# Attention and the gated layer in one loop of a four-layer graph network

## The chip, the cores and the metric

The kernel runs on one core of a Trainium2 chip. Its time is the device time of one launch in microseconds (us), the median of three runs. The profile comes from one further execution. Engines are named as in the profile: PE (TensorE matmul), PEld (its weight load), DVE (VectorE), ACT (ScalarE), POOL (GpSimd), SP (SyncE, which here only issues DMAs). PE writes to PSUM, which has eight banks; DVE and ACT read it, POOL does not.

## The reference

64 graphs of 128 nodes with 256 features each (x is 64 x 128 x 256, float32) and one 128 x 128 adjacency matrix go through four residual layers. Each first normalises and clips.

```python
h = jnp.maximum(_layernorm(x, axis=-1), 0.0)
x = x + _L0_gnn_ref(h, ..., adj)          # graph attention, one head
h = jnp.maximum(_layernorm(x, axis=-1), 0.0)
x = x + _L1_gnn_ref(h, adj, ...)          # attention, 8 heads of 32
h = jnp.maximum(_layernorm(x, axis=-1), 0.0)
x = x + _L2_gnn_ref(h, adj, adj, ...)     # gated layer, 3 steps
h = jnp.maximum(_layernorm(x, axis=-1), 0.0)
x = x + _L3_gnn_ref(h, adj, ...)          # adj @ h @ W + bias
```

The two layers that the change concerns:

```python
# attention
q, k, v = (x @ W + b).reshape(b, n, 8, 32)            # each with its own W and b
scores = einsum('bqhd,bkhd->bhqk', q, k) / sqrt(32) + (1 - adj) * -1e9
out = einsum('bhqk,bkhd->bqhd', softmax(scores), v).reshape(b, n, d) @ Wo + bo
# gated layer
h = x
for _ in range(3):
    av = concat(in_mat @ h, out_mat @ h)
    z = sigmoid(lin(av, w3) + lin(h, u3)); r = sigmoid(lin(av, w4) + lin(h, u3))
    hv = tanh(lin(av, w5) + lin(r * h, u5))
    h = (1 - z) * h + z * hv
```

## The kernel before, in words

The whole of x stays in SBUF. Work goes in 16 groups of four graphs (512 token columns, two chunks of 128 features). Four functions run one after another, and each engine has its own instruction list in each: `gat_layer`, `attention_layer`, `gated_layer`, `conv_layer`. Every matmul operand is split into a high and a low float16 part, and `product` (line 60) adds three products, so a product of two 256-feature operands takes six matmuls. A pair of evictions follows each result: ACT writes the high part, and DVE or POOL subtracts it from the full value to get the low part. The order of the work on each engine is the written order of its `body`; engines meet only at semaphores.

`attention_layer` works graph by graph, with the stages of several graphs and the projections of the next group interleaved. A graph's scores take eight matmuls (line 958) on stacks of 96 rows (three parts of a 32-feature head) that SP has copied together by 24 DMAs a group (line 703). DVE masks and takes the maximum (lines 738, 744), POOL subtracts it (798), ACT takes the exponential (877), PE turns the probabilities (944), ACT and DVE split them (854, 750), PE mixes them with v, whose 33rd column of ones gives the row sum, DVE divides (773, 777), PE turns the result (968), and after another split comes the output product.

`gated_layer` works in slots: one step t of one group. Two groups (streams) alternate, so that step t of one stream stands between steps t-1 and t of the other. In a slot PE does the neighbours' sum into `gru_a_ps`, the product of h into `gru_gate_ps`, the two gates from it, then the candidate's two products into `gru_mix_ps`. Between them ACT and DVE split a, take r, form r times h, split that, take z. After the candidate, ACT takes the tanh (1316), DVE forms the new h (1168, 1199, 1175), ACT and POOL split it (1285, 1242), and SP turns it with four DMA transposes (1112) for the neighbours' sum two slots later. 48 slots in all. A group that has ended is turned back by PE (1389) and added to x (1162). PSUM is used by three pairs of banks.

## Time and profile before

| | us |
|---|---|
| median of three runs (1489.76 to 1489.99) | 1489.79 |
| the profiled execution's own time | 1489.17 |
| its span | 1487.4 |
| constants and graph attention, 0 to 247.71 | 247.7 |
| attention layer, 247.71 to 660.88 | 413.2 |
| gated layer, 660.88 to 1376.80 | 715.9 |
| last layer, 1376.80 to 1487.40 | 110.6 |

The span runs from the first to the last instruction; some 1.8 us of the time lie around it. The page's list of costliest groups is headed by the gated layer's matmuls. A matmul's mean is its latency: the next one starts before it has ended, so what PE needs for a run of matmuls is read from the starts of successive rows of the timeline.

### The profile page before, as it was taken

The page shows a single profiled execution, that of the slowest core. Times are in us where ns is not written, and L with a number is a line of the kernel's source. Part 1 is how long each engine was busy: PE and PEld are TensorE (multiplying, and loading weights), DVE is VectorE, ACT ScalarE, POOL GpSimd, SP SyncE. Part 2 cuts the span into 40 slices and gives each one's busy share as a digit, 9 for nine tenths or more (in the row PEclk, how much of TensorE's full clock was granted, in tenths as well). Part 3 has the DMA queues.
Part 4 walks back from the last instruction along what each step waited for, and adds up shares of the span by engine and source line. Part 5 has one row for each costly group of instructions (what it writes and reads, how often), then busy time and mean ns, then how long its engine had stood idle before and what let it go on. Part 6 is the DMA issues. An engine that isn't in the chain of part 4 may idle for free. (4 is left out here: it accounts for less than half of the span.)

```text
span 1487.4 us, 30065 instructions
## 1 busy us (share of the span) xinstructions
PE 1266.8 (85%) x10150; PEld 803.0 (54%) x10150; DVE 1138.7 (77%) x2198; ACT 893.5 (60%) x1611; POOL 694.8 (47%) x747
## 2 busy tenths in 40 slices
PE   0776774688989989859999999999999999999476
PEld 0555652467767676644454555545455555554465
DVE  6788984398898988876776777778676777865897
ACT  1676763688888888744545545454544545454574
POOL 3365765689999999842212121221212122110585
PEclk9998997899999999979999999999999999999799
DMA  4420000323223232201211212121211111120022
GB/s 143 132 71 0 0 1 1 75 66 76 66 61 78 58 76 62 67 6 38 43 33 40 38 34 42 28 42 28 42 32 39 36 34 37 34 41 17 29 99 99
DMA packets 156457, 72.29 MB, mean 49 GB/s; under 512 B 111472, under 2 KB 156272, under 8 KB 156400
## 3 DMA queue, kind: packets, MB, share of 16 engines
q1 hardware_dynamic: 156400, 71.56, 20.2%
q8 instruction: 32, 0.52, 0.2%
q14 instruction: 25, 0.20, 0.0%
HBM read 12.79 MB, written 8.39 MB: 14 GB/s over the span
## 5 line engine op out<-in xcount | busy, mean ns | idle before, releaser
L60 PE MATMUL gru_gate_ps<-gru_aT,w_split 128*128 128x512 f16 x1152 | 256.5, 379 | 0.0
L60 PEld LDWEIGHTS gru_gate_ps<-gru_aT,w_split 128*128 128x128 f16 x1152 | 112.7, 98 | 135.9
L1242 POOL TENSOR_TENSOR gru_hT<-gru_h,gru_hT 128x512 f16<-128x512 f32 x64 | 73.9, 1155 | 239.0 <-ACT gru_hT L1285 239.0
L1316 ACT ACTIVATE gru_new<-gru_mix_ps,bias_h 128x512 f32<-128x512 f32 x96 | 66.0, 687 | 194.9 <-PE gru_mix_ps L60 194.9
L1188 DVE SCALAR_TENSOR_TENSOR gru_r<-gru_r,gru_h 128x512 f32<-128x512 f32 x96 | 68.2, 711 | 111.6 <-ACT gru_r L1292 111.6
L798 POOL TENSOR_TENSOR att_score<-att_score,att_row_max 128x512 f32<-128x512 f32 x128 | 133.1, 1042 | 41.8 <-DVE att_row_max L744 41.7
L1249 POOL TENSOR_TENSOR gru_h<-gru_hT 128x512 f32<-128x512 f16 x32 | 44.4, 1408 | 217.1 <-DMA gru_hT<-gru_rows 217.1
L60 PE MATMUL gru_gate_ps<-gru_hT,w_split 128*128 128x512 f16 x576 | 133.0, 381 | 0.5 <-DMA gru_hT<-gru_rows 0.5
L60 PE MATMUL gru_mix_ps<-gru_aT,w_split 128*128 128x512 f16 x576 | 132.1, 379 | 0.0
L60 PE MATMUL gru_mix_ps<-gru_rh,w_split 128*128 128x512 f16 x576 | 132.1, 379 | 0.0
L1168 DVE SCALAR_TENSOR_TENSOR gru_new<-gru_z,gru_new 128x512 f32<-128x512 f32 x96 | 66.1, 688 | 78.8 <-ACT gru_new L1316 78.8
L1292 ACT ACTIVATE gru_r<-gru_gate_ps,bias_r 128x512 f32<-128x512 f32 x96 | 66.0, 687 | 80.0 <-PE gru_gate_ps L60 80.0
L750 DVE TENSOR_TENSOR att_probT<-att_probT_ps,att_probT 128x512 f16<-128x512 f32 x128 | 82.2, 683 | 29.0 <-ACT att_probT L854 28.1
L60 PE MATMUL att_front_ps<-att_hT,w_split 128*128 128x512 f16 x384 | 97.2, 392 | 7.3 <-DVE att_hT L762 3.1
L877 ACT ACTIVATE att_prob<-att_score 128x512 f32<-128x512 f32 x128 | 84.3, 659 | 25.4 <-POOL att_score L798 23.6
L1175 DVE SCALAR_TENSOR_TENSOR gru_h<-gru_new,gru_kept 128x512 f32<-128x512 f32 x96 | 97.1, 1012 | 1.7
L60 PEld LDWEIGHTS gru_mix_ps<-gru_rh,w_split 128*128 128x128 f16 x576 | 56.3, 98 | 68.0
L60 PEld LDWEIGHTS gru_mix_ps<-gru_aT,w_split 128*128 128x128 f16 x576 | 56.3, 98 | 64.6
L738 DVE SCALAR_TENSOR_TENSOR att_score<-att_score_ps,mask_bias 128x512 f32<-128x512 f32 x128 | 83.0, 681 | 7.6 <-PE att_score_ps L958 7.6
L1199 DVE SCALAR_TENSOR_TENSOR gru_kept<-gru_z,gru_h 128x512 f32<-128x512 f32 x96 | 87.0, 946 | 0.0
L60 PEld LDWEIGHTS gru_gate_ps<-gru_hT,w_split 128*128 128x128 f16 x576 | 54.5, 98 | 58.0 <-issue 1.1
L60 PE MATMUL gru_a_ps<-adjT,gru_rows 128*128 128x128 f16 x1152 | 73.4, 221 | 12.2 <-DVE gru_rows L1153 12.2
(158 smaller groups left out, 3023.3 us busy)
## 6 DMA issues: line engine op xcount, KB each, us to landing
att_stack_q<-att_qT SPq DMA_DIRECT2D x192, 64.0 KB, 2.0
att_stack_k<-att_kT SPq DMA_DIRECT2D x192, 64.0 KB, 2.0
x_res<-in_x SPq DMA_DIRECT2D x16, 512.0 KB, 3.6
out<-x_res SPq DMA_DIRECT2D x16, 512.0 KB, 2.9
raw_weights<-in_weights SPq DMA_DIRECT2D x1, 3328.0 KB, 15.1
gru_rows<-gru_hT SPq DMA_TRANSPOSE x128, 2.4
gru_hT<-gru_rows SPq DMA_TRANSPOSE x64, 2.4
rows<-in_rows SPq DMA_DIRECT2D x1, 512.0 KB, 4.2
```

The lines of the kernel that those rows point to most:

```text
L60: last = pe.matmul(out, stationary(a, c), moving(b, c), start=start and c == 0 and n == 0, stop=stop and c == chunks - 1 and n == len(PART ...
L738: dve.scalar_tensor_tensor(score[b % 2][:, half(h), :], score_ps[:, half(h), :], scale, k.mask_bias[:].broadcast_to([P, 4, NODES]), ALU.mu ...
L750: dve.tensor_tensor(probT[:, LO, half(h), :], probT_ps[:, half(h), :], probT[:, HI, half(h), :], ALU.subtract).then_inc(probT_lo, 1)
L798: pool.tensor_tensor(score[b % 2][:, half(h), :], score[b % 2][:, half(h), :], row_max[:, b % 2, half(h), :].broadcast_to([P, 4, NODES]), ...
L877: act.activation(prob[(b - 1) % 2][:, half(h), :], score[(b - 1) % 2][:, half(h), :], ACT.Exp).then_inc(prob_ready, 1)
L1168: dve.scalar_tensor_tensor(new[:, c, :], z[:, c, :], 1.0, new[:, c, :], ALU.add, ALU.mult).then_inc(scaled, 1)
L1175: dve.scalar_tensor_tensor(s.st.h[(s.t + 1) % 2][:, c, :], new[:, c, :], 2.0 ** s.t, kept[:, c, :], ALU.mult, ALU.subtract).then_inc(h_rea ...
L1188: dve.scalar_tensor_tensor(r[:, c, :], r[:, c, :], 1.0, h[:, c, :], ALU.add, ALU.mult).then_inc(rh_full, 1)
L1199: dve.scalar_tensor_tensor(kept[:, c, :], z[:, c, :], 1.0, h[:, c, :], ALU.subtract, ALU.mult).then_inc(kept_ready, 1)
L1242: pool.tensor_tensor(s.st.hT[:, LO, c, :], s.st.h[(s.t + 1) % 2][:, c, :], s.st.hT[:, HI, c, :], ALU.subtract).then_inc(h_lo, 1)
L1292: act.activation(r[:, c, :], gate_ps[:, c, :], ACT.Tanh, scale=scale, bias=k.bias_r[:, c:c + 1]).then_inc(r_ready, 1)
L1316: act.activation(new[:, c, :], mix_ps[:, c, :], ACT.Tanh, scale=0.5 ** s.t, bias=k.bias_h[:, c:c + 1]).then_inc(new_ready, 1)
```

## The change

The attention layer and the gated layer become one function, `attention_and_gates`, with one loop over groups. A body at group g holds three gated steps (slot 0: step 1 of group g-1, slot 1: step 0 of group g, slot 2: step 2 of group g-1) and, around them, attention work of later groups: the scores of the four graphs of group g+2, the mixing of two graphs of g+1 and two of g+2, the output product of four graphs of g+1, the projections of g+3 and the normalisation of g+4. The loop runs from g = -4 to g = 17, so that all parts exist together for g = 1 to 11 and, but for the normalisation, 12.

Besides: the gated layer's `a` and candidate share one pair of banks, the gates another, and the attention shares the last four (`mid_side_ps`). The scores are 24 matmuls of 32 rows at four row positions, without stacks. The mask and the row's extreme are one DVE operation for each head, with a scale of its own sign, and ACT's exponential takes the extreme as its bias, so POOL's subtraction goes. Probabilities, the mixed result and the normalised rows are turned by DMA transposes on SP instead of PE. The new h is (z+1)/2 times (candidate - h), plus h: POOL forms the difference, DVE does four operations of 512 columns for it instead of six, and POOL takes the low part of r times h from DVE. k.mask_bias is scaled by sqrt(32) in the constants.

The diff, cut to its core (`At` and `Graph` only hold indices; the helpers not shown have the operations of before with other operands):

```diff
-def attention_layer(nc, sem, dram, k):
-        score_ps = ps("score_ps", [P, HEADS, NODES])
-        probT_ps = ps("probT_ps", [P, HEADS, NODES])
-        mix_ps = ps("mix_ps", [P, HEADS, HEAD + 1])
-        out_ps = ps("out_ps", [P, FEATURES])
-        front_ps = ps("front_ps", [P, CHUNKS, TOKENS])
...
-def gated_layer(nc, sem, dram, k):
-        a_ps = ps("a_ps", [P, CHUNKS, TOKENS])
-        gate_ps = ps("gate_ps", [P, CHUNKS, TOKENS])
-        mix_ps = ps("mix_ps", [P, CHUNKS, TOKENS])
...
+def attention_and_gates(nc, sem, dram, k):
...
+        a_ps = ps("a_ps", [P, CHUNKS, TOKENS])
+        gate_ps = ps("gate_ps", [P, CHUNKS, TOKENS])
+        side_ps = ps("side_ps", [P, 4, TOKENS])
+        mix_ps = side_ps[:, 0, 0:HEADS * (HEAD + 1)].rearrange("p (h e) -> p h e", h=HEADS)
+        out_ps = side_ps[:, 1, 0:FEATURES]
+        front_ps = side_ps[:, 2:4, :]
...
+            def __init__(self, g, slot):
+                self.group = g.shift(0 if slot == 1 else -1)
+                self.t = (1, 0, 2)[slot]
+                self.n = g.index * 3 + (slot - 2)
...
+            def mixing(self, i):
+                at, b = ((self.late, 2), (self.late, 3), (self.now, 0), (self.now, 1))[i]
+                return Graph(at, b) if at else None
+            for d in range(-4, 2):
+                body(Body(0, d))
+            with eng.Fori(1, (GROUPS - 4) // 2) as pairs:
+                body(Body(pairs, 0))
+                body(Body(pairs, 1))
+            for d in range(GROUPS - 4, GROUPS + 2):
+                body(Body(0, d))
...
+            def body(now):
+                if now.scored_last():
+                    turn_prob(now.scored_last())
+                if now.start:
+                    st = streams[now.g.parity]
+                    if now.vacated:
+                        sp.wait_ge(r_sum, now.vacated.n * CHUNKS + 1)
+                        settle(sp, s)
+                    turn_norm(gru, now.start, st.rows, st.hT, st.hT_in)
+                if now.mixing(0):
+                    turn_mixed(now.mixing(0))
+                if now.scored(0):
+                    turn_prob(now.scored(0))
+                if now.before[1]:
+                    turn_state(now.before[1])
+                if now.mixing(1):
+                    turn_mixed(now.mixing(1))
+                    turn_prob(now.scored(1))
+                if now.mixing(2):
+                    turn_mixed(now.mixing(2))
+                if now.before[2]:
+                    turn_state(now.before[2])
+                if now.norm:
+                    if now.norm.from_group(1):
+                        sp.wait_ge(v_ready, now.norm.index * 2)
+                        settle(sp, s)
+                    turn_norm(att, now.norm, att_rows, att_hT, att_hT_in)
+                if now.scored(2):
+                    turn_prob(now.scored(2))
+                if now.mixing(3):
+                    turn_mixed(now.mixing(3))
...
+            def renew(step):
+                for c in range(CHUNKS):
+                    dve.wait_ge(change_ready, step.n * CHUNKS + c + 1)
+                    dve.wait_ge(z_ready, step.n * CHUNKS + c + 1)
+                    dve.scalar_tensor_tensor(new[:, c, :], z[:, c, :], 1.0, new[:, c, :], ALU.add,
+                                             ALU.mult).then_inc(gated_ready, 1)
+                for c in range(CHUNKS):
+                    dve.wait_ge(gated_ready, step.n * CHUNKS + c + 1)
+                    dve.scalar_tensor_tensor(step.st.h[:, c, :], new[:, c, :], 0.5, step.st.h[:, c, :],
+                                             ALU.mult, ALU.add).then_inc(h_ready, 1)
...
+                for i in range(4):
+                    last = dve.tensor_tensor_reduce(score[x.parity][:, 4 * h + i, :], side_ps[:, i, nodes(h)],
+                                                    k.mask_bias[:, 0, :], -scale, FAR, ALU.add, ALU.min,
+                                                    row_min[:, x.parity, 4 * h + i:4 * h + i + 1])
+                last.then_inc(masked, 1)
...
+            def body(now):
+                step, before = now.steps[0], now.before[0]
+                if step:
+                    a_low(step)
+                if before:
+                    renew(before)
+                if now.scored(0):
+                    mask(now.scored(0), 0)
+                    mask(now.scored(0), 1)
+                if now.start:
+                    dve.wait_ge(att.rows_hi, (now.norm.index if now.norm else GROUPS) * CHUNKS)
+                    normalise(gru, now.start)
+                if step:
+                    reset(step)
+                if now.start:
+                    rows_low(gru, now.start, streams[now.g.parity].rows)
+                if now.ended:
+                    finish(now.ended)
+                others(now, 0)
+                if now.front:
+                    project_low(now.front, q_hi, q_lo, qT, k.bias_q)
+                renorm(now, 0)
...
+                if now.scored(1):
+                    mask(now.scored(1), 1)
+                if before:
+                    renew(before)
+                others(now, 1)
+                if now.front:
+                    project_low(now.front, k_hi, k_lo, kT, k.bias_k)
+                if step:
+                    reset(step)
...
+                if step:
+                    reset(step)
+                if now.norm:
+                    if now.norm.from_group(4):
+                        dve.wait_ge(gru.rows_hi, (now.norm.index - 3) * CHUNKS)
+                    normalise(att, now.norm)
+                others(now, 3)
+                if now.norm:
+                    rows_low(att, now.norm, att_rows)
+                renorm(now, 3)
+                if now.late:
+                    moments(gru, now.late)
...
+            def change(step):
+                for c in range(CHUNKS):
+                    pool.wait_ge(new_ready, step.n * CHUNKS + c + 1)
+                    pool.tensor_tensor(new[:, c, :], new[:, c, :], step.st.h[:, c, :], ALU.subtract).then_inc(change_ready, 1)
...
+            def exponential(x, h):
+                act.wait_ge(masked, x.n * 2 + h + 1)
+                for i in range(4 * h, 4 * h + 4):
+                    last = act.activation(score[x.parity][:, i, :], score[x.parity][:, i, :], ACT.Exp, scale=-1.0,
+                                          bias=row_min[:, x.parity, i:i + 1])
+                last.then_inc(exp_ready, 1)
...
+                if now.scored(1):
+                    exponential(now.scored(1), 0)
+                if before:
+                    h_high(before)
+                if now.scored(1):
+                    exponential(now.scored(1), 1)
+                if now.front:
+                    project_high(now.front, k_ready, k_hi, kT, k.bias_k)
+                if now.mixing(1):
+                    mixed_high(now.mixing(1))
+                if step:
+                    reset(step)
+                    rh_high(step)
...
+                if now.scored(3):
+                    exponential(now.scored(3), 0)
+                if step:
+                    update(step)
+                if now.scored(3):
+                    exponential(now.scored(3), 1)
+                if now.norm:
+                    if now.norm.from_group(1):
+                        act.wait_ge(att_hT_in, now.norm.index * HT_DMAS)
+                    rows_high(att, now.norm, att_rows)
+                if now.scored(3):
+                    prob_high(now.scored(3))
+                if now.mixing(3):
+                    mixed_high(now.mixing(3))
...
+            def neighbours(step):
+                st = step.st
+                if step.t == 0:
+                    pe.wait_ge(gru.rows_hi, (step.group.index + 1) * CHUNKS)
+                    pe.wait_ge(gru.rows_lo, (step.group.index + 1) * CHUNKS)
+                for c in range(CHUNKS):
+                    if step.after_first:
+                        pe.wait_ge(new_ready, step.n * CHUNKS - CHUNKS + c + 1)
+                    if step.t > 0:
+                        pe.wait_ge(st.rows_in[c], step.turns * 32)
...
+                if i > 0 and now.front:
+                    pe.wait_ge((q_lo, k_lo, v_lo)[i - 1], (now.front.index + 1) * CHUNKS)
+                if x.after(3):
+                    pe.wait_ge(mixed_ready, x.at.index * GROUP + (i - 2))
+                if x.after(5):
+                    pe.wait_ge(x_ready, x.at.index * GROUP + (i - 4))
+                if x.after(1):
+                    pe.wait_ge(masked, x.n * 2)
+                j = x.at.parity
+                for c in range(CHUNKS):
+                    for m, (a, b) in enumerate(PARTS):
+                        for q in range(4):
+                            lanes = slice(q * HEAD, (q + 1) * HEAD)
+                            last = pe.matmul(side_ps[:, q, nodes(c)], qT[j][lanes, a, c, nodes(x.b)],
+                                             kT[j][lanes, b, c, nodes(x.b)], start=m == 0, stop=m == len(PARTS) - 1,
+                                             tile_position=(q * HEAD, 0))
+                last.then_inc(scores_ready, 1)
...
+            def others(now, i):
+                if now.scored(i):
+                    pe.wait_ge(masked, (now.scored(i).n + 1) * 2)
+                if now.mixing(i):
+                    mix_graph(now.mixing(i))
+                if now.closing(i):
+                    project_out(now.closing(i))
+                f = now.front
+                if f and i == 0:
+                    pe.wait_ge(att_hT_in, (f.index + 1) * HT_DMAS)
+                    if f.from_group(1):
+                        pe.wait_ge(v_lo, f.index * CHUNKS)
+                    project(f, "q", q_ready)
+                if f and i == 1:
+                    pe.wait_ge(q_lo, (f.index + 1) * CHUNKS)
+                    project(f, "k", k_ready)
+                if f and i == 2:
+                    pe.wait_ge(k_lo, (f.index + 1) * CHUNKS)
+                    project_v(f)
+                    def side(p):
+                        if p % 2 == 0 and p < 8 and now.scored(p // 2):
+                            score_graph(now, p // 2)
+                        if p % 2 == 1:
+                            others(now, p // 2)
+                    if step:
+                        neighbours(step)
+                        gate_from_h(step)
+                    side(slot * 3)
+                    if step:
+                        gates_from_a(step)
+                    if ended:
+                        turn(ended, now.vacated)
+                    side(slot * 3 + 1)
+                    if step:
+                        candidate(step, ended)
+                    side(slot * 3 + 2)
```

PE, the gated layer before: one slot (`gru_a_ps` the neighbours' sum, `gru_gate_ps` the gates, `gru_mix_ps` the candidate).

```order
L60 MATMUL gru_a_ps<-adjT,gru_rows 128x128 x24
L60 MATMUL gru_gate_ps<-gru_hT,w_split 128x512 x12
L60 MATMUL gru_gate_ps<-gru_aT,w_split 128x512 x24
L60 MATMUL gru_mix_ps<-gru_aT,w_split 128x512 x12
L60 MATMUL gru_mix_ps<-gru_rh,w_split 128x512 x12
```

PE after: slot 1 of a body (`mid_side_ps` is all of the attention's PSUM: mixing 128x33, output product 128x256 x6, k projection 128x512 x12, scores on row tiles, v projection 128x256 x24).

```order
L61 MATMUL mid_a_ps<-adjT,mid_rows 128x128 x24
L61 MATMUL mid_gate_ps<-mid_hT,w_split 128x512 x12
L61 MATMUL mid_side_ps<-mid_v,mid_probT 128x33 x24
L61 MATMUL mid_side_ps<-w_split,mid_mixedT 128x256 x6
L61 MATMUL mid_side_ps<-mid_att_hT,w_split 128x512 x12
L61 MATMUL mid_gate_ps<-mid_aT,w_split 128x512 x24
L1382 MATMUL mid_side_ps<-mid_kT,mid_qT 128x128 x24
L61 MATMUL mid_a_ps<-mid_aT,w_split 128x512 x12
L61 MATMUL mid_a_ps<-mid_rh,w_split 128x512 x12
L61 MATMUL mid_side_ps<-mid_v,mid_probT 128x33 x24
L61 MATMUL mid_side_ps<-w_split,mid_mixedT 128x256 x6
L61 MATMUL mid_side_ps<-w_split,mid_att_hT 128x256 x24
```

Attention work stands in three places of the slot, and the candidate's products go to `mid_a_ps`, into which the next slot's neighbours' sum is written too.

ACT, the gated layer before: from one slot's split of a to the next one's.

```order
L1279 CAST gru_aT<-gru_a_ps 128x512 x2
L1285 CAST gru_hT<-gru_h_0 128x512 x2
L1292 ACTIVATE gru_r<-gru_gate_ps,bias_r 128x512 x2
L1297 CAST gru_rh<-gru_r 128x512 x2
L1301 ACTIVATE gru_z<-gru_gate_ps,bias_z 128x512 x2
L1316 ACTIVATE gru_new<-gru_mix_ps,bias_h 128x512 x2
```

ACT after: the same stretch in slot 1 of a body.

```order
L1150 ACTIVATE mid_new<-mid_a_ps,bias_h 128x512 x2
L1155 CAST mid_aT<-mid_a_ps 128x512 x2
L1196 ACTIVATE mid_score<-mid_score,mid_row_min 128x128 x4
L1160 CAST mid_hT<-mid_h 128x512 x2
L1196 ACTIVATE mid_score<-mid_score,mid_row_min 128x128 x4
L1184 ACTIVATE mid_kT<-mid_side_ps,bias_k 128x512 x2
L1212 CAST mid_mixed_split<-mid_mixed 128x256
L1165 ACTIVATE mid_r<-mid_gate_ps,bias_r 128x512 x2
L1171 CAST mid_rh<-mid_r 128x512 x2
```

Between the split of a and the tanh of r (L1165) now stand the exponentials, the split of h, the high part of k and the split of a mixed result.

ACT after: the end of slot 2 and the candidate's tanh (L1150) that follows.

```order
L1196 ACTIVATE mid_score<-mid_score,mid_row_min 128x128 x4
L1178 ACTIVATE mid_z<-mid_gate_ps,bias_z 128x512 x2
L1194 REGISTER_ALU
L1196 ACTIVATE mid_score<-mid_score,mid_row_min 128x128 x4
L1290 ISA
L1141 ISA
L1143 ACTIVATE mid_att_rows<-mid_normed 128x512 x2
L1205 CAST mid_prob<-mid_score 128x512 x2
L1212 CAST mid_mixed_split<-mid_mixed 128x256
L1150 ACTIVATE mid_new<-mid_a_ps,bias_h 128x512 x2
```

The tanh stood right behind z before; now four further groups stand between.

## Rows read from the trace of the kernel before

**Rows 1.** The page, busy time, share of the span and instructions of each engine.

```profile
PE 1266.8 (85%) x10150; PEld 803.0 (54%) x10150; DVE 1138.7 (77%) x2198; ACT 893.5 (60%) x1611; POOL 694.8 (47%) x747
```

**Rows 2.** Windows of attention and gated layer: span, engines' busy time, clock, DMA.

```profile
core 0: us, PE busy (x) PEld busy (x) DVE busy (x) ACT busy (x) POOL busy (x), PEclk, DMA share, GB/s
247.71:660.88 413.17, 348.16 (x3968) 265.36 (x3968) 338.25 (x741) 328.88 (x672) 348.24 (x416) 0.95 0.26 62
660.88:1376.80 715.92, 702.70 (x4160) 361.76 (x4160) 513.01 (x832) 352.88 (x576) 137.76 (x128) 0.99 0.18 36
```

**Rows 3.** Timeline of PE, one slot of the gated layer: start, duration, instructions.

```profile
1023.25 1.50 PE L60 MATMUL gru_a_ps<-adjT,gru_rows 128*128 128x128 f16 x24
1024.59 2.75 PE L60 MATMUL gru_gate_ps<-gru_hT,w_split 128*128 128x512 f16 x12
1027.18 5.34 PE L60 MATMUL gru_gate_ps<-gru_aT,w_split 128*128 128x512 f16 x24
1032.36 1.04 PE L1389 MATMUL gru_a_ps<-identity,gru_h 128*128 128x128 f32 x8
1033.24 2.75 PE L60 MATMUL gru_mix_ps<-gru_aT,w_split 128*128 128x512 f16 x12
1035.83 2.75 PE L60 MATMUL gru_mix_ps<-gru_rh,w_split 128*128 128x512 f16 x12
1038.42 1.50 PE L60 MATMUL gru_a_ps<-adjT,gru_rows 128*128 128x128 f16 x24
```

**Rows 4.** Timeline of PE late in the attention layer.

```profile
640.85 0.76 PE L60 MATMUL att_mix_ps<-att_v,att_probT 128*128 128x33 f16 x24 [0.80 <-issue]
641.46 0.82 PE L60 MATMUL att_out_ps<-w_split,att_mixedT 128*128 128x256 f16 x6
642.11 1.77 PE L944 MATMUL att_probT_ps<-identity,att_prob 128*128 128x128 f32 x8
643.68 1.06 PE L958 MATMUL att_score_ps<-att_stack_k,att_stack_q 96*128 96x128 f16 x8
```

**Rows 5.** Timeline of PE at the attention layer's start: q, k, v.

```profile
257.27 4.07 PE L60 MATMUL att_front_ps<-att_hT,w_split 128*128 128x512 f16 x12 [1.42 <-DVE att_hT L762]
262.70 2.76 PE L60 MATMUL att_front_ps<-att_hT,w_split 128*128 128x512 f16 x12 [1.36 <-ACT att_q_full L892]
266.82 2.79 PE L60 MATMUL att_front_ps<-w_split,att_hT 128*128 128x256 f16 x24 [1.36 <-ACT att_k_full L892]
```

**Rows 6.** DVE groups by line: count, busy, mean ns of one.

```profile
L1180 DVE TENSOR_TENSOR gru_aT<-gru_a_ps,gru_aT 128x512 f16<-128x512 f32 x96 | 61.8, 684 | 1.6 <-ACT gru_aT L1279 1.6
L777 DVE TENSOR_TENSOR att_mixed<-att_mix_ps,att_inv_sum 128x256 f32<-128x256 f32 x64 | 27.2, 425 | 3.3
```

**Rows 7.** Timeline of DVE and POOL around one new h.

```profile
1053.06 0.69 DVE L1175 SCALAR_TENSOR_TENSOR gru_h<-gru_new,gru_kept 128x512 f32<-128x512 f32 x1
...
1055.43 1.15 POOL L1242 TENSOR_TENSOR gru_hT<-gru_h,gru_hT 128x512 f16<-128x512 f32 x1 [10.70 <-ACT gru_hT L1285]
...
1055.47 1.66 DVE L1175 SCALAR_TENSOR_TENSOR gru_h<-gru_new,gru_kept 128x512 f32<-128x512 f32 x1
```

**Rows 8.** ACT groups by line.

```profile
L1292 ACT ACTIVATE gru_r<-gru_gate_ps,bias_r 128x512 f32<-128x512 f32 x96 | 66.0, 687 | 80.0 <-PE gru_gate_ps L60 80.0
L1297 ACT CAST gru_rh<-gru_r 128x512 f16<-128x512 f32 x96 | 58.9, 613 | 12.9 <-DVE gru_r L1188 12.8
L848 ACT COPY att_out_copy<-att_out_ps 128x256 f32<-128x256 f32 x64 | 24.1, 377 | 11.9 <-PE att_out_ps L60 11.7
```

**Rows 9.** POOL groups by line.

```profile
L1242 POOL TENSOR_TENSOR gru_hT<-gru_h,gru_hT 128x512 f16<-128x512 f32 x64 | 73.9, 1155 | 239.0 <-ACT gru_hT L1285 239.0
L798 POOL TENSOR_TENSOR att_score<-att_score,att_row_max 128x512 f32<-128x512 f32 x128 | 133.1, 1042 | 41.8 <-DVE att_row_max L744 41.7
```

**Rows 10.** The transposes of line 1112 on SP's queue: duration ns, and landing.

```profile
L1112 SPq DMA_TRANSPOSE gru_rows<-gru_hT x128: 1188/1192/2247, 691.2 to 1351.9; - x128
...
DMA to landing us min/median/max: 2.4/2.4/4.0
```

**Rows 11.** Waits of the gated layer: who for whom, total us, times, longest.

```profile
PEld gru_a_ps L60 <- DVE gru_rows L1153: 12.7, 1, 12.7
```

**Rows 12.** Timeline at the gated layer's start: statistics, the two streams' transposes.

```profile
660.88 1.41 DVE L1133 BATCH_NORM_STATS2 gru_stats<-x_res 128x6 f32<-128x256 f32 x4 [3.15 <-PEq L569]
...
666.38 12.29 SPq L1103 DMA_TRANSPOSE gru_hT<-gru_rows  x8
```

1115 lines of the change are left out of this document (490 added, 625 removed).

## The prediction

> **What bounds the kernel now.** First the page's busy shares [rows 1]: PE is busiest with 85%, yet that mixes four layers. So the second view is the windows of the two layers that change [rows 2]. In the gated layer PE is busy 702.7 of 715.9 us at clock 0.99: PE is its bound, and the only long wait for the weight load is the first one, 12.7 us [rows 11]. In the attention layer PE (348), POOL (348), DVE (338) and ACT (329) are all near 80% of 413.2 us: no engine bounds it alone, chains between them do. In the gated layer POOL is busy 137.8 us and ACT 352.9, so there is room beside PE. The reader should see the aim of the merge in this: 413 us of mixed work against a layer in which only PE is full.
>
> The mid part runs from 247.71 to 1376.80, 1129.1 us. Nothing outside it is touched but one constant. The profiled execution took 1489.17 us, its span 1487.4, so 1.8 lie around it; it is 0.6 below the median of 1489.79, which I add at the end.
>
> **The floor that PE sets after the change.** From starts of successive rows [rows 3]: neighbours 1.34, h product 2.59, gates 5.18, candidate 2.59 + 2.59, together 14.29 us a slot, and 0.88 for turning an ended group back. Three slots and one turn: 43.75 us a body. Attention adds, a body: four mixings of 0.61 and four output products of 0.65 [rows 4], 5.0; projections of q and k at some 2.6 each and v at 2.7 [rows 5], less the last matmul's latency of 0.1 to 0.2, 7.9; and four scores. 24 small matmuls on row tiles are not in the trace. Nearest row from above: the neighbours' 24 pairs of 128 columns, 1.34 us [rows 3]; from below: the old eight with 96 rows, which began at 643.68 with the next work 0.6 to 0.85 us behind, so a fourfold overlap would give about 0.4. I take 1.0, nearer the row with the same count: 4.0 a body. Sum 60.7 us; all 16 groups 971 us. Gone from PE are the turning of the probabilities, of which 1.77 us is one graph's row [rows 4] and 1.04 the undisturbed pace, and of mixed results and normalised rows: some 6.2 us a group, 100 us in all.
>
> On the scores a page pulls the other way. The row says that 24 weight loads with matmuls of 128 columns take 1.34 us [rows 3]. The Trainium skill (TensorE: Matmul & The Clock Gate, LDWEIGHTS) says that a load's time goes by its columns and not by its rows, so loads of 32 rows save nothing; the same page (Packing small matmuls) has row tiles overlap, 3.07 times faster with 512 columns. By the first, 1.34 a graph, by the second 0.44: a body at 62.1 or 58.5, so +16 or -27 us over 12 bodies. No run here shows which yet; neither decides the sign.
>
> **The other engines, a body.** From durations of one operation: a DVE operation on 512 columns 0.64 back to back (0.68 alone), on 256 0.42 [rows 6].
> - DVE: three steps of eight operations, 15.1; 32 masks with a second small operation that reads the minimum out. Not in the trace: bounds 0.16 (a quarter of 0.64) and 0.425 (the 256 row), I take 0.35 since every pair has two fixed costs: 11.2; two normalisations 8.9; low parts of q, k, v 3.9; finish, additions, mixed results 5.5. Sum 44.6.
> - ACT: 12 operations of 0.61 to 0.69 and their like a step, 19.1; h 2.5; 32 exponentials of 128 columns, bounds 0.26 (the 613 and 377 rows extrapolated to 128) and 0.52, I take 0.35: 11.2; the rest 12.7 [rows 8]. Sum 45.5.
> - POOL: 20 operations of 1.155 and six of 1.04, and smaller ones [rows 9]. Sum 37.6.
> - SP: 40 transposes of 1.19 on its queue [rows 10], 47.6, each landing 2.4 or more after issue. Before, this line had 128 in all, 8 a group.
>
> No engine reaches 60.7, so PE stays the floor. But all queues are at 60 to 80% and in a fixed order, and PSUM is shared, so what counts is which queue is late at each of PE's waits. Three places:
>
> *Slot 0, x_done.* From the end of the low part of a, DVE has renew 2.5, mask 2.8, normalise 1.4, reset 1.3, rows_low 1.3, finish 1.3 and about 2 of port waits (below), 12.6 us, before PE may put the candidate into `a_ps`. PE has in that time 1.0 + 1.0 + 5.2 + 0.9 + 3.9 = 12.0. Stall about 1.
>
> *Slot 1, r.* From the end of the neighbours' sum: split of a 1.5, DVE half a mask 1.4 and renew 3.4 (ACT sits at the split of h for it), then ACT 1.3 + 1.4 + 1.3 + 0.4 + 0.7 until the first r: 11.4. PE comes to z after 2.6 + 3.9 + 2.6 = 9.1. Stall about 2.3; in the kernel before, ACT had nothing between and PE never waited there. The mask before the mixing costs 0.3 more.
>
> *Slot 2 and its end.* `a` behind the v split and the minimum of the fourth graph behind renew and two sets of statistics: 1.8. Then ACT has, from the high part of r times h, 1.4 + 1.3 + 1.4 + 1.2 + 1.2 + 0.4 = 6.9 us and the tanh's 0.7; PE needs the tanh 4.5 us after that point, since the next neighbours' sum goes into the same banks. Stall 3.1. Before, the candidate had its own banks and the tanh stood right behind z.
>
> Together 8.5, and some ten more semaphore hops of 0.1 on the path: 9.3. A full body takes **70 us**. What hides the small edits: the low part of r times h on POOL costs 0.5 more a chunk, under 2.6 us of PE's product from a and others; first_state and bias sit in POOL's idle third.
>
> *The port.* A new h took 0.69 us alone, and 1.66 when it began 0.04 us after a POOL operation of 1.15 [rows 7]: it ended 0.5 us after that one. The Trainium skill (SBUF — State Buffer, Who interferes with whom) says that a DVE operation with two SBUF inputs and a POOL operation that reads SBUF exclude each other for their whole length. The trace agrees. By that rule all 22 such DVE operations of a body are exposed, +0.97 each at most, 21 us; without it none. I have taken 4 to 5 of these us on the path, since POOL is busy little over half the time and most of them fall into waits.
>
> **Filling and draining.** The first bodies have little or nothing of the gated layer beside them, and scores, mask and projections share one set of banks, so they run in series. g = -4: statistics to SP 5.5 and four transposes with landing 6.5, from [rows 12] (660.88 to 666.38, and half of 12.29): 12. g = -3: three projections at 4.07, 2.8, 2.8, each with 1.6 of two evictions behind it, and 12 of the next normalisation: 27. g = -2: four times score 1, mask 2.8, projection 2.6, evictions 1.7, and the normalisation: 36. g = -1: 41, with the output products. g = 0: 50, with one step. Sum 166. At the end g = 13 to 16 and the last turn: 57, 48, 45, 43: 193, in which the last step waits some 8 us for its own predecessor. The 12 full bodies: 840.
>
> Mid part 166 + 840 + 193 = 1199 against 1129.1: +70. Span 1557.3, time 1559.1, on the median's scale **1560 us**, 4.7% slower. PE's 971 us would have been 158 below 1129; 111 go to the stalls of 12 bodies, 117 to filling and draining.
>
> **Rivals.**
> *PE stays full (faster).* The stalls at the three places come from my guesses for masks and exponentials; if those cost their lower bounds, DVE has 6 and ACT 3 us less a body and places one and three vanish. For it speaks that no engine's sum passes 46 of 60.7, and that in the gated layer PE waited for nothing. Body 62, filling and draining 350: 1094, -35, time 1455.
> *Break-even.* Body 64.2 with my filling gives 1129: 1490.
> *SP's queue decides.* 40 transposes and their 36 waits come to 50 us; the four of the normalisation stand ahead of two sets of probabilities and of the four that the next first step needs, and begin only when ACT has written its last rows, so some 20 us of issue follow in one piece. For it speaks the row of 1.19; against it, that my walk lands them 3 us before use. Once they are 3 us later they decide: body 75, time 1620.
> *The port decides (slower).* If most of the 22 meet POOL, DVE has 66 us and its waits: body 78, time 1655.
> *The change doesn't overlap as it says.* If the attention's work in a slot were simply added to the slots, a body would be 43.8 + 25.8 (413.2 / 16) = 69.6, the same as my forecast; the trace would tell by PE's gaps, which would be long and few.
>
> **How the numbers follow.** Forecast, body 66 to 74, time 1511 to 1608: 0.49. PE full: 0.28. Break-even: 0.06. SP: 0.08. Port: 0.09. The range of 8 in 10 takes in the likelier halves of the outer cases: 1450 to 1650; the likeliest case's own is 1511 to 1608. Within 0.2% (3 us), about what a measurement of this kernel can tell from no change: 0.03. Faster: 0.28 and a part of break-even, 0.30. Slower: 0.67.
>
> **What would show it.** PE's loop period in the new trace: 60 to 62 or about 70. PE's idle time ahead of the third and fourth product of `mid_gate_ps` (waiting for ACT's r), ahead of `mid_a_ps` in slot 0 (for DVE's x_res) and ahead of the neighbours' sum (for ACT's `mid_new`): about 2, 1 and 3 us a body. DVE's mask pair near 0.35 and its new h between 0.69 and 1.66. The first gated step about 130 us after 247.7. Wrong it is if PE is busy over 95% in the loop, if the transposes are issued in less than 1.19, or if filling and draining take far from 359 us.

## The result, and the profile after

The changed kernel takes 1598.28 us (median of four runs, 1589.42 to 1602.02) against 1489.89 for the kernel before on the same chip: ratio 1.0704, 95% interval 1.0647 to 1.0761. It is 7.0% slower where 4.7% was forecast, inside the range. The profiled execution has a span of 1596.4 us. The page's first part, to be laid beside [rows 1]:

```profile
PE 1225.9 (77%) x10406; PEld 713.5 (45%) x10406; DVE 1050.9 (66%) x2806; ACT 872.9 (55%) x1771; POOL 848.1 (53%) x779
```

PE is busy 41 us less than before, and the span is 109 us longer. Where PE idles is read from the windows of the mid part, cut at the start of the first body with three steps and at the end of the twelfth (columns as in [rows 2]):

```profile
247.70:430.80 183.10, 84.47 (x852) 46.56 (x853) 85.97 (x336) 72.19 (x173) 54.43 (x56) 0.71 0.27 53
430.80:1281.90 851.10, 744.25 (x6282) 397.76 (x6280) 576.00 (x1625) 492.87 (x1058) 483.82 (x431) 0.97 0.37 68
1281.90:1487.50 205.60, 181.49 (x1253) 94.58 (x1251) 99.61 (x221) 95.91 (x177) 103.28 (x92) 0.96 0.23 45
```

PE idles 98.6 us in the fill, 106.9 in the twelve bodies and 24.1 in the drain, 229.6 in all. Before, it idled 65.0 us in the attention layer and 13.2 in the gated one [rows 2], 78.2 in all. So the merge pays 151 us of new idle time for 41 us less of busy time. The busy time also holds what a lower clock cost: the second experiment below has the same matmuls, and there PE is busy 982.1 us in the same three parts, where it was 1050.9 before and is 1010.2 here. The merge thus removed 69 us of PE work, and 28 of them went to the lower clock.

| | forecast | measured |
|---|---|---|
| fill, to the first body with three steps | 166 | 183.1 |
| twelve bodies | 840 | 851.1 (70.9 each) |
| drain | 193 | 205.6 |
| mid part | 1199 | 1239.8 |

One body on PE (timeline, columns as in [rows 3]):

```profile
575.79 1.51 PE L61 MATMUL mid_a_ps<-adjT,mid_rows 128*128 128x128 f16 x24 [1.77 <-ACT mid_new L1150]
...
579.83 0.51 PE L1382 MATMUL mid_side_ps<-mid_kT,mid_qT 32*128 32x128 f16 x24
580.27 5.35 PE L61 MATMUL mid_gate_ps<-mid_aT,w_split 128*128 128x512 f16 x24
...
587.31 0.76 PE L61 MATMUL mid_side_ps<-mid_v,mid_probT 128*128 128x33 f16 x24 [0.81 <-DVE mid_row_min L918]
...
592.02 2.76 PE L61 MATMUL mid_a_ps<-mid_aT,w_split 128*128 128x512 f16 x12 [0.70 <-DVE x_res L907]
...
600.54 2.76 PE L61 MATMUL mid_gate_ps<-mid_hT,w_split 128*128 128x512 f16 x12 [1.27 <-DMA mid_hT<-mid_rows]
...
613.46 4.06 PE L61 MATMUL mid_gate_ps<-mid_aT,w_split 128*128 128x512 f16 x12 [3.72 <-ACT mid_r L1165]
...
634.71 2.76 PE L61 MATMUL mid_gate_ps<-mid_aT,w_split 128*128 128x512 f16 x12 [0.43 <-ACT mid_r L1165]
...
645.94 1.23 PE L61 MATMUL mid_a_ps<-adjT,mid_rows 128*128 128x128 f16 x19 [1.80 <-ACT mid_new L1150]
```

Behind the first row stand six short gaps, 8.7 us, five of them below 2. The largest stands in slot 1, and the product behind it took 4.06 us where its like take 2.76: after the 3.72 us wait the granted clock was 0.69 in the window 610.8 to 615.8 and 0.50, the lower level of 1.2 GHz, from 613.46 to 615.00. Those 1.3 us are lost too. Over ten bodies (527.2 to 1236.6) the view of waits sums up PE (us in total, times, longest):

```profile
PE mid_gate_ps L61 <- ACT mid_r L1165: 35.8, 20, 3.8
PE mid_gate_ps L61 <- DMA mid_hT<-mid_rows: 20.1, 10, 3.6
PE mid_a_ps L61 <- ACT mid_new L1150: 18.7, 10, 2.8
PE mid_a_ps L61 <- DVE x_res L907: 6.1, 9, 0.9
PE mid_side_ps L61 <- DVE mid_row_min L918: 4.7, 6, 0.8
```

Who makes r late in slot 1 takes the other engines' timelines. SP first, then POOL, DVE and ACT:

```profile
578.78 5.54 SPq L793 DMA_TRANSPOSE mid_probT<-mid_prob  x4
584.51 2.46 SPq L804 DMA_TRANSPOSE mid_mixedT<-mid_mixed_split  x2
587.24 5.19 SPq L793 DMA_TRANSPOSE mid_probT<-mid_prob  x4
592.79 5.18 SPq L772 DMA_TRANSPOSE mid_hT<-mid_rows  x4
```

```profile
595.65 0.67 POOL L1082 TENSOR_TENSOR mid_mixed_split<-mid_mixed,mid_mixed_split 128x256 f16<-128x256 f32 x1 [2.74 <-ACT mid_mixed_split L1212]
600.56 2.26 POOL L1063 TENSOR_TENSOR mid_h<-mid_hT 128x512 f32<-128x512 f16 x2 [4.24 <-DMA mid_hT<-mid_rows]
602.78 2.50 POOL L1043 TENSOR_TENSOR mid_new<-mid_new,mid_h 128x512 f32<-128x512 f32 x2
605.23 3.17 POOL L1076 TENSOR_TENSOR mid_prob<-mid_score,mid_prob 128x512 f16<-128x512 f32 x2
```

```profile
604.09 3.30 DVE L895 SCALAR_TENSOR_TENSOR mid_new<-mid_z,mid_new 128x512 f32<-128x512 f32 x2 [2.64 <-POOL mid_new L1043]
607.31 2.24 DVE L899 SCALAR_TENSOR_TENSOR mid_h<-mid_new,mid_h 128x512 f32<-128x512 f32 x2
```

```profile
608.99 1.22 ACT L1160 CAST mid_hT<-mid_h 128x512 f16<-128x512 f32 x2 [7.92 <-DVE mid_h L899]
610.11 1.27 ACT L1196 ACTIVATE mid_score<-mid_score,mid_row_min 128x128 f32<-128x128 f32 x4
611.29 1.24 ACT L1184 ACTIVATE mid_kT<-mid_side_ps,bias_k 128x512 f16<-128x512 f32 x2
612.43 0.39 ACT L1212 CAST mid_mixed_split<-mid_mixed 128x256 f16<-128x256 f32 x1
612.72 1.26 ACT L1165 ACTIVATE mid_r<-mid_gate_ps,bias_r 128x512 f32<-128x512 f32 x2
```

On SP, 578.78 are graph 2's probabilities, 587.24 graph 3's, and 592.79 the new group's normalised rows. The low parts of these rows were written by 590.8 (DVE, line 874: 589.49 and 1.28), the high parts before, but SP had four transposes of probabilities ahead of them and reached them at 592.79. They landed at 600.5. POOL stood 4.24 us at the first state of the next group, which needs them, and the change of slot 0's step, whose candidate ACT had written by 598.1, queued behind it until 602.78. From there it is a chain: change, renewal, split of h (ACT idle for 7.92 us), an exponential, k, the attention's result, and only then r. SP's order, POOL's order and ACT's order each stretch it; which one matters is for the runs.

### The profile page after: what moved, and what is told of

It reads as the page before. It is cut to its first block and busy times, and to the rows that moved or that the text cites. A ratio compares the mean times of both kernels' runs of the same rounds, so it can differ in the third digit from the quotient of the medians.

```text
span 1596.4 us, 31743 instructions
## 1 busy us (share of the span) xinstructions
PE 1225.9 (77%) x10406; PEld 713.5 (45%) x10406; DVE 1050.9 (66%) x2806; ACT 872.9 (55%) x1771; POOL 848.1 (53%) x779
## 3 DMA queue, kind: packets, MB, share of 16 engines
q8 instruction: 82, 1.34, 0.4%
## 5 line engine op out<-in xcount | busy, mean ns | idle before, releaser
L61 PE MATMUL mid_gate_ps<-mid_aT,w_split 128*128 128x512 f16 x1152 | 278.1, 397 | 50.2 <-ACT mid_r L1165 45.2
L1054 POOL TENSOR_TENSOR mid_rh<-mid_r,mid_rh 128x512 f16<-128x512 f32 x96 | 116.6, 1235 | 180.6 <-ACT mid_rh L1171 180.6
L1076 POOL TENSOR_TENSOR mid_prob<-mid_score,mid_prob 128x512 f16<-128x512 f32 x128 | 176.3, 1398 | 21.4 <-ACT mid_prob L1205 21.4
L1196 ACT ACTIVATE mid_score<-mid_score,mid_row_min 128x128 f32<-128x128 f32 x512 | 160.4, 390 | 26.4 <-DVE mid_row_min L918 26.4
L61 PE MATMUL mid_gate_ps<-mid_hT,w_split 128*128 128x512 f16 x576 | 141.7, 399 | 27.4 <-DMA mid_hT<-mid_rows 27.4
L918 DVE CUSTOM_DVE_ANT_0 mid_score<-mid_side_ps,mask_bias 128x128 f32<-128x128 f32 x512 | 114.4, 285 | 71.7 <-PE mid_side_ps L1382 47.6
L895 DVE SCALAR_TENSOR_TENSOR mid_new<-mid_z,mid_new 128x512 f32<-128x512 f32 x96 | 112.3, 1208 | 63.1 <-POOL mid_new L1043 63.1
L1043 POOL TENSOR_TENSOR mid_new<-mid_new,mid_h 128x512 f32<-128x512 f32 x96 | 121.2, 1275 | 55.6 <-ACT mid_new L1150 55.1
L61 PE MATMUL mid_a_ps<-mid_aT,w_split 128*128 128x512 f16 x576 | 135.2, 385 | 14.1 <-DVE x_res L907 14.1
L61 PE MATMUL mid_a_ps<-mid_rh,w_split 128*128 128x512 f16 x576 | 132.6, 380 | 0.0
L61 PE MATMUL mid_side_ps<-mid_att_hT,w_split 128*128 128x512 f16 x384 | 98.5, 411 | 35.6 <-DMA mid_att_hT<-mid_att_rows 20.6
L1165 ACT ACTIVATE mid_r<-mid_gate_ps,bias_r 128x512 f32<-128x512 f32 x96 | 63.1, 684 | 80.8 <-PE mid_gate_ps L61 80.7
L1150 ACT ACTIVATE mid_new<-mid_a_ps,bias_h 128x512 f32<-128x512 f32 x96 | 64.8, 687 | 57.4 <-PE mid_a_ps L61 57.4
L61 PEld LDWEIGHTS mid_a_ps<-mid_aT,w_split 128*128 128x128 f16 x576 | 54.7, 99 | 81.6 <-DVE x_res L907 20.1
```

Source lines behind the costliest of these rows:

```text
L61: last = pe.matmul(out, stationary(a, c), moving(b, c), start=start and c == 0 and n == 0, stop=stop and c == chunks - 1 and n == len(PART ...
L895: dve.scalar_tensor_tensor(new[:, c, :], z[:, c, :], 1.0, new[:, c, :], ALU.add, ALU.mult).then_inc(gated_ready, 1)
L918: last = dve.tensor_tensor_reduce(score[x.parity][:, 4 * h + i, :], side_ps[:, i, nodes(h)], k.mask_bias[:, 0, :], -scale, FAR, ALU.add, A ...
L1043: pool.tensor_tensor(new[:, c, :], new[:, c, :], step.st.h[:, c, :], ALU.subtract).then_inc(change_ready, 1)
L1054: pool.tensor_tensor(rh[:, LO, c, :], r[:, c, :], rh[:, HI, c, :], ALU.subtract).then_inc(rh_lo, 1)
L1076: pool.tensor_tensor(prob[x.parity][:, LO, heads(h), :], score[x.parity][:, heads(h), :], prob[x.parity][:, HI, heads(h), :], ALU.subtract ...
```

## The experiments

"A body" is a tenth of the time from slot 1 of the third body to slot 1 of the thirteenth: 70.9 us in the changed kernel. PE's waits below are over the same ten. The experiments ran on several chips, on which the kernel before had medians of 1489.9 to 1493.1 us. So the ratio to the kernel before is the measure, and a difference of a few us between two times, as given below, says little without the body or the trace. By ratios the first experiment gives 55 us and the second 78, where the times say 59 and 81.

**1. POOL's order.** In POOL's body:

```diff
-                if now.start:
-                    first_state(now.start)
                 if now.before[1]:
                     change(now.before[1])
...
                     h_low(now.before[1])
+                if now.start:
+                    first_state(now.start)
```

> One edit of the changed kernel (1598.3 us): GpSimd makes the first state of the next group (it waits for hT of the new rows) behind the low half of the state split of slot 0's step, no longer ahead of that step's change. Theory A (the order on GpSimd starts the chain: change waits 4.2 us behind the first state, so new h, ACT's split of h, and behind it r of slot 1, are late, and PE waits 3.7 us at r): a body loses 3 to 4 us, 1545 to 1560 us, and PE's wait at mid_r of slot 1 falls under 1 us. Theory B (ACT's own queue is what is late, its two exponentials, k and the attention output stand ahead of r whatever GpSimd does): under 1 us a body, 1585 to 1600. Theory C (first state now comes too late for VectorE's reset of slot 1, the wait only changes its place): within 1 us a body of the changed kernel, or slower, 1590 to 1615, with the wait now at mid_rh.

1539.5 us, 58.8 less, ratio to before 1.0332 (1.0298 to 1.0365); body 66.2. Theory A has the mechanism, and the gain passes its range: 4.7 us a body where 3 to 4 were expected. The wait for r gives 3.2 of them, and 1.5 are the clock: PE's busy time in ten bodies falls from 620.3 to 605.7 us. The waits:

```profile
PE mid_gate_ps L61 <- DMA mid_hT<-mid_rows: 19.0, 10, 3.1
...
PE mid_gate_ps L61 <- ACT mid_r L1165: 4.3, 10, 0.4
```

PE still waits for hT as before; the wait for r has fallen from 35.8 to 4.3. So the late r follows from when h is ready, and the length of ACT's queue alone doesn't make it late. ACT's order is the other half of the chain, as the fourth experiment shows.

**2. SP's order.** In SP's body the four transposes of the new rows go ahead of graph 3's probabilities:

```diff
-                if now.scored_last():
-                    turn_prob(now.scored_last())
                 if now.start:
...
                     turn_norm(gru, now.start, st.rows, st.hT, st.hT_in)
+                if now.scored_last():
+                    turn_prob(now.scored_last())
```

> One edit of the changed kernel (1598.3 us): on SP the four transposes of the new group's normalised rows stand ahead of the four of the probabilities of graph 3. In the steady bodies they were issued 3.8 us after the rows were ready. Theory A (SP's order makes hT late, which holds PE 1.3 us at the gate product of slot 1 and GpSimd's first state 4.2 us): hT lands 3 to 4 us earlier, a body loses 1.3 to 4 us, 1545 to 1580. Theory B (SP is full in that stretch and the probabilities of graph 3 become what PE waits for in slot 1): the gate product's wait goes and a wait at mid_side_ps for mid_probT of 1 to 5 us comes, 1590 to 1640.

1517.5 us, 80.8 less, ratio 1.0182 (1.0153 to 1.0210); body 64.7. Theory A, at more than its upper end, since this edit removes PE's own wait for hT and the one on POOL at once:

```profile
PE mid_a_ps L61 <- ACT mid_new L1150: 17.7, 10, 1.8
PE mid_gate_ps L61 <- ACT mid_r L1165: 9.4, 19, 1.1
```

No wait for hT is left, and the granted clock of the ten bodies is 1.00 instead of 0.97. PE's busy time for the same work fell from 620.3 to 600.5 us. So of the 6.2 us a body, 2.6 are r, 2.0 hT and 2.0 the clock that the waits had cost, less 0.4 that PE now waits elsewhere.

**3. ACT's order at the handover.** `prob_high` of graph 3 goes from the end of ACT's body to behind the next body's `candidate`, ahead of `a_high`.

> One edit of the changed kernel (1598.3 us): ACT's copy of the high half of graph 3's probabilities moves from ahead of the candidate's tanh of slot 2 to behind it (1.0 us of ACT's queue). PE waits 1.8 to 2.8 us for this tanh when it goes from body to body. Theory A (ACT's queue is what makes the tanh late): 0.8 to 1.2 us a body less, 1580 to 1588 us. Theory B (the tanh waits for the product of the candidate, and the copy ahead of it lay in idle time): within 0.3 us a body, 1593 to 1603. Theory C (the probabilities of graph 3 come to SP later and push the transposes of the new rows back): slower by 1 to 2 us a body, 1612 to 1625.

1596.4 us (1591.4 to 1596.7), not to be told from 1598.3. Theory B gave that number, but its reason is wrong. Slot 2 did get 1.0 us shorter (18.9 to 17.9), and PE's wait for the tanh fell from 18.7 to 8.5 us in ten bodies. Slot 0 got 1.0 longer (22.0 to 23.0), where the same 1.1 us of ACT now stood ahead of `a_high`: PE's waits for the split of a, the mask and the h that is turned rose from 7.5 to 15.1 us. Slot 1 got 0.4 longer. The work had moved from one place of the path to another.

**4. ACT's order in slot 1.** `reset` of slot 1, which takes r, goes ahead of `h_high`, k and `mixed_high`; the second four exponentials go with it, still ahead of it.

> One edit of the changed kernel (1598.3 us): in slot 1 ACT takes r ahead of its split of the state (and of k and the attention output), where it stood behind all of them. Theory A (ACT's order is enough to explain PE's 3.7 us at r of slot 1, and the split of the state has slack until slot 2's neighbours): a body loses 2.5 to 3.7 us, 1550 to 1565. Theory B (the split of the state has no slack: its four transposes back to rows then hold PE at the neighbours of slot 2): the wait goes from mid_gate_ps<-mid_r to mid_a_ps<-mid_rows, within 1 us a body, 1585 to 1612.

1559.4 us, 38.9 less, ratio 1.0451 (1.0415 to 1.0488); body 68.1. r's wait is gone just as in the first experiment, but the body gains 2.8 us and not 4.7, since new waits have come:

```profile
PE mid_side_ps L1383 <- DVE mid_kT L948: 12.5, 10, 1.2
...
PE mid_gate_ps L61 <- ACT mid_r L1165: 4.3, 10, 0.4
PE mid_a_ps L61 <- POOL mid_rh L1054: 3.9, 10, 0.4
```

Theory A, near its lower end. Theory B's wait at the neighbours did not come; k's halves and the low part of r times h are late instead. Mending the late h at its source is worth more than going around it.

**5. SP's load.** Only the high half of the probabilities is transposed, and PE reads zeros for the low half. SP's order is that of the changed kernel, and it still waits for POOL's low halves before it transposes.

> The changed kernel (1598.3 us) in which SP transposes only the high half of the probabilities (the low half that TensorE reads stays zero): 8 of the 40 transposes of a body and 9.5 of some 48 us of SP are gone, the order of SP is as it was. Theory A (SP's load in the stretch before the new rows is what makes hT late): the new rows' transposes are issued when the rows are ready, as with the other order of SP: a body of 64.5 to 66 us, 1510 to 1535. Theory B (the order matters because of what SP waits for, the late low halves of GpSimd, not because of its own time): a body of 69 us or more, 1575 to 1600.

1519.1 us, ratio 1.0185 (1.0160 to 1.0209); body 65.2, and no wait for hT. It gives the same as the second experiment: what made hT late was SP's own time in that stretch (ten transposes in the 14.0 us from 578.78 to 592.79), and not something that SP waited for.

**6. SP's order for the attention.** `turn_prob` of graph 2 goes ahead of `turn_norm(att, ...)`. In the five bodies up to the first gated step PE's largest gaps looked like this:

```profile
372.45 0.83 PE L1382 MATMUL mid_side_ps<-mid_kT,mid_qT 32*128 32x128 f16 x24 [3.78 <-DVE mid_mixed L929]
383.76 0.84 PE L61 MATMUL mid_side_ps<-mid_v,mid_probT 128*128 128x33 f16 x24 [10.48 <-issue]
```

> The changed kernel (1598.3 us) with SP's four transposes of the probabilities of graph 2 ahead of the four of the attention's normalised rows. In the five bodies without gated steps PE sat 11.4, 11.4 and 10.5 us after the last scores, and the first thing behind that gap needs these probabilities. Theory A (the fill is long because SP's order holds back a ready transpose): each such body 3 to 5 us shorter, the first gated step begins 10 to 20 us earlier, the steady bodies are as they were, 1580 to 1590. Theory B (the gap is the chain of the normalisation, four rows, transposes, query, which comes no earlier): within 3 us in the fill, 1594 to 1600. Theory C (in the steady bodies GpSimd has these low halves late, and the attention's rows now wait behind them): 1605 to 1630.

1585.8 us, 12.5 less, ratio 1.0645 (1.0623 to 1.0667). From the attention's first statistics to the first gated step it is 131.7 us instead of 141.0, and the first slot 0 of the first complete body is 3.6 shorter; the steady bodies are as they were (71.0). Theory A, a little under its 10 us up to the first gated step. The times alone don't show it, as the two intervals of the ratio overlap (1.0647 to 1.0761 for the changed kernel); the traces do, since the first and fourth experiments, which leave the fill as it was, have 138.9 us for the 131.7 here.

**7. The port.** The kernel of the second experiment, with POOL's low half of the probabilities cut to 16 of 512 columns; the rest of that half stays zero.

> The kernel of the second experiment (rows transposed first, 1517.5 us, body 64.7 us) with GpSimd's low half of the probabilities cut to 4 of 128 columns of each head (the rest of that half stays zero, so the attention output is not the reference's). GpSimd's eight subtractions a body (1.43 us each, 11 us) shrink to about 0.1 us each. Theory A (the shared port of VectorE and GpSimd decides the step): the renewal L895 falls from 1226 ns towards the 690 ns it has when GpSimd is idle, the state's split is 1 us earlier in each of three slots, and a body loses 1.5 to 3 us, 1475 to 1498. Theory B (after the first two experiments' order PE has cover for both engines, so contention costs busy time and no time of the chain): under 0.5 us a body, 1508 to 1520, though L895 gets faster.

1484.0 us, 33.5 less than that kernel, ratio 0.9955 (0.9938 to 0.9972); body 62.7 instead of 64.7. The renewal's first operation took 767 ns instead of 1226. Slot 0 went from 21.9 to 20.1 or 21.1, slot 1 from 23.8 to 23.2. Theory A. The twelve bodies give 24 of the 33.5 us, and 7 more come behind them. The run cannot tell the port from POOL's shorter queue; the next one can.

**8. The port alone.** The kernel of the second experiment and one wait more:

```diff
+                if now.before[0]:
+                    pool.wait_ge(h_ready, (now.before[0].n + 1) * CHUNKS)
                 if now.scored_last():
                     prob_low(now.scored_last())
```

> The kernel with the new rows first on SP (1517.5 us, body 64.7 us), and one wait more: on GpSimd the low half of graph 3's probabilities waits in slot 0 until VectorE has renewed the state, so that the two don't run beside each other. GpSimd idled some 6 us behind this work. Theory A (the shared port stretches VectorE's renewal, 4.6 us where it has 2.6 alone, and VectorE's chain a_low, renewal, masks, finish sets the end of slot 0): slot 0 falls from 21.9 to 20.5 to 21.2 us, 1500 to 1510 us. Theory B (slot 0 is set by something else than VectorE's chain): slot 0 within 0.3 us of 21.9, 1514 to 1521. Theory C (GpSimd's low half comes 2 us later, and SP and PE feel it in slot 1): slower, 1525 to 1540.

1505.9 us, 11.5 less, ratio 1.0106 (1.0089 to 1.0123); slot 0 20.6 instead of 21.9. POOL does the same work, only later. Theory A: DVE's renewal is on the path of slot 0, and the work beside it on POOL had stretched it. DVE's groups in 512.3 to 1151.7 (count, busy us, mean ns), first of the changed kernel, then of the second experiment's, on which this one builds, then of this one:

```profile
L895 DVE SCALAR_TENSOR_TENSOR mid_new<-mid_z,mid_new 128x512 f32<-128x512 f32 x55 | 71.5, 1339 | 37.8 <-POOL mid_new L1043 37.8
L899 DVE SCALAR_TENSOR_TENSOR mid_h<-mid_new,mid_h 128x512 f32<-128x512 f32 x55 | 49.7, 942 | 0.0
L887 DVE SCALAR_TENSOR_TENSOR mid_r<-mid_r,mid_h 128x512 f32<-128x512 f32 x54 | 34.7, 684 | 1.1
```

```profile
L895 DVE SCALAR_TENSOR_TENSOR mid_new<-mid_z,mid_new 128x512 f32<-128x512 f32 x60 | 71.0, 1223 | 7.6 <-POOL mid_new L1043 7.6
L899 DVE SCALAR_TENSOR_TENSOR mid_h<-mid_new,mid_h 128x512 f32<-128x512 f32 x60 | 47.1, 825 | 0.0
```

```profile
L895 DVE SCALAR_TENSOR_TENSOR mid_new<-mid_z,mid_new 128x512 f32<-128x512 f32 x60 | 57.9, 1004 | 7.6 <-POOL mid_new L1043 7.6
L899 DVE SCALAR_TENSOR_TENSOR mid_h<-mid_new,mid_h 128x512 f32<-128x512 f32 x60 | 44.2, 777 | 0.0
```

The wait took 219 and 48 ns off the two, 1.6 us of DVE a body, of which the body shows 0.8. Line 887 has the same kind of operation and size as 895 and runs when POOL stands idle: 684 ns.

**9. Three edits together:** the second, third and sixth.

> Three edits at once: new rows first on SP (-81 us alone), the copy of graph 3's probabilities behind the candidate's tanh on ACT (-2 us alone), graph 2's probabilities ahead of the attention's rows on SP. Theory A (the handover of bodies costs 1.8 us, which the second edit alone could not give back because slot 1 was late anyway): a body of 63.3 to 63.9 us against 64.7, and a fill 10 to 20 us shorter, 1485 to 1500. Theory B (the probabilities of graph 3 are now late for SP and for PE in slot 1): a body of 65 us or more, 1510 to 1530.

1508.8 us, ratio 1.0127 (1.0107 to 1.0147). The fill is shorter (130.2 to the first gated step), the body is still 64.7, and the time lies between the ranges of the two theories, in neither. Slot 2 17.9 and slot 0 23.0, as in the third experiment. DVE and PE at the start of a slot 0:

```profile
871.46 1.29 DVE L880 TENSOR_TENSOR mid_aT<-mid_a_ps,mid_aT 128x512 f16<-128x512 f32 x2 [3.03 <-issue]
```

```profile
872.80 5.35 PE L61 MATMUL mid_gate_ps<-mid_aT,w_split 128*128 128x512 f16 x24 [1.23 <-DVE mid_aT L880]
```

The gates' product, which had not waited at this place in the body of the changed kernel above (580.27), here waits 1.23 us for the split of a. Over ten bodies, against the second experiment, the wait for the tanh fell from 17.7 to 10.0 us; 2.4 came back at the split of a, 2.1 at the mask, 1.5 at the h that is turned and 2.3 as busy time.

**10. Slot 0.** On top: the copy behind `a_high`, `finish` ahead of the low rows on DVE, and the wait of the eighth experiment.

> The combination of three edits (1508.8 us, body 64.7 us), in which slot 2 had lost 1.0 us and slot 0 had gained 1.1 us because the copy of graph 3's probabilities now stood ahead of ACT's a_high, plus three edits in slot 0: that copy moves behind a_high, VectorE's finish of the old group goes ahead of its low rows of the new one, and GpSimd's low half of graph 3 waits for the renewed state. Theory A (slot 0 is set by the chain a_high, a_low, renewal, masks, finish, PE): a body of 62.3 to 63.3 us, 1480 to 1492 us. Theory B (the port and the order don't matter there, only the place of the copy): a body of 63.7, 1493 to 1500.

1493.6 us (11 runs), ratio 1.0024 (1.0012 to 1.0036); body 63.5. Time and body lie at the near end of theory B, yet its reason doesn't hold: moving the copy could take slot 0 from 23.0 back to 22.0, and it fell to 21.2 (21.8 in some bodies), and PE's wait for x_res, 6.7 us in ten bodies of the second experiment, is all but gone (0.2 from 600 to 1160). So theory A's chain is there and was worth less than forecast. Which of the three edits gave how much is separated only for the wait.

**11. The fill.** On top: in the four bodies without a gated step, the attention's normalisation runs beside the projections instead of behind everything:

```diff
+                self.fills = self.norm is not None and not any(self.steps)
...
+                if now.fills and i == 0:
+                    norm_stats(now)
+                if now.fills and i == 1:
+                    normalise(att, now.norm)
+                if now.fills and i == 2:
+                    rows_low(att, now.norm, att_rows)
```

> The kernel before this one in the list, with the attention's normalisation pulled to the start of the four bodies that hold no gated step (on VectorE, GpSimd and ACT), where it stood at their end. Theory A (the fill is a serial chain norm, rows, transposes, query, key, value of each group, and the norm can run beside the projections): the first gated step begins 12 to 30 us earlier than in the kernel before this one, all else the same, 1455 to 1478 us. Theory B (the fill is bound by the masks, probabilities and transposes of SP of the graphs, not by the norm): under 6 us.

1478.4 us, 15.2 less, ratio 0.9929 (0.9913 to 0.9945). From the first statistics to the first gated step 116.1 us instead of 131.1. Theory A for the fill (15.0 us earlier), and the time is 0.4 above its range; the body is as before, 63.5. The serial chain of the norm was a good part of what the fill waited for.

**12. POOL's order on top of all.**

> The kernel with the shorter fill (1478.4 us, body 63.3 us), with the first experiment's edit on top: GpSimd makes the next group's first state behind the split of slot 0's step. Alone this edit gave 59 us. Theory A (what is left of it in the faster kernel: the change of slot 1 starts 0.9 to 1.5 us behind its operands, and PE still waits 0.7 us at r of slot 1): 0.4 to 1.0 us a body, 1464 to 1474 us. Theory B (the two edits of GpSimd's and of SP's order repaired the same wait, so nothing is left): within 4 us of 1478.4.

1469.8 us, ratio to before 0.9850 (0.9826 to 0.9875); body 63.0, 0.5 less than in the eleventh, and PE's wait for r went from 7.5 to 4.3 us in ten bodies. Theory A. This kernel is 1.5% faster than the kernel before and 8% faster than the changed one. Its windows, cut at the start of the first body with three steps and near the end of the twelfth:

```profile
247.70:403.00 155.30, 86.15 (x852) 46.70 (x853) 79.07 (x336) 72.09 (x173) 54.69 (x56) 0.74 0.34 63
403.00:1153.00 750.00, 715.74 (x6269) 390.95 (x6268) 550.65 (x1625) 489.61 (x1054) 463.80 (x429) 1.00 0.42 77
1153.00:1358.90 205.90, 181.08 (x1266) 95.12 (x1264) 100.06 (x221) 97.67 (x182) 104.88 (x94) 0.97 0.24 46
```

PE idles 34.3 us where it idled 106.9, and 69.2 in the fill where it idled 98.6. The drain was not touched. Nothing of the merge's design was changed for that, only the order within the queues.

## Why the forecast came out as it did, by its steps

**PE's floor: too high by 2.2 us a body.** The score of a graph was taken at 1.0 us; the row above has 24 matmuls from 579.83 to 580.27, 0.44. The floor is then 58.5. The step that took the row with the same count was wrong. The Trainium skill (TensorE: Matmul & The Clock Gate, Packing small matmuls), which the forecast had set beside its sum, has four row tiles 3.07 times faster, measured with 512 columns. The trace agrees at 128 columns: 1.34 [rows 3] over 0.44 is 3.05. The other reading, 1.34 a graph, did not come.

**Stalls: too low by about 2 in the body shown, 3 on average.** 9.3 us were forecast (the terms as written add up to 9.5). In the body shown PE's gaps make 8.7 us, the product at the lower clock 1.3, and 1.6 are left to its 70.15 us: hops, and the latency of the last matmul ahead of each gap, not broken down. Floor and stalls erred in opposite directions, and among the stalls slot 1 was too low and slot 2 too high. That the forecast's 70 us stand so near the 70.9 measured is in part luck.

- Slot 0, x_done: about 1, measured 0.70 and 0.81 for the mask.
- Slot 1, r: 2.3 forecast from ACT's queue, 3.7 measured, and 1.27 for hT and 1.3 of clock for which nothing was planned. Here two steps failed. "first_state and bias sit in POOL's idle third" left out that the first state waits 4.24 us for a DMA and that `change` is queued behind it. And the walk that landed hT's transposes "3 us before use" was off by 4: they landed 1.3 us late. The forecast had named this mechanism in its rival of SP's queue, with a chance of 0.08 and as a thing that decides or doesn't. It decided part of every body: an edit of SP's order alone made the kernel 80.8 us faster.
- Slot 2 and its end: 1.8 and 3.1 forecast, 0.43 and 1.80 measured.

**DVE and the mask.** A mask and its read of the minimum were taken at 0.35 us. Measured, eight of them take 1.77 us, 0.22 each (start us, us):

```profile
343.36 0.29 DVE L918 CUSTOM_DVE_ANT_0 mid_score<-mid_side_ps,mask_bias 128x128 f32<-128x128 f32 x1 [0.43 <-issue]
...
345.05 0.08 DVE L918 DVE_READ_ACCUMULATOR2_ANT mid_row_min<- 128x1 f32 x1
```

That is 4 us a body less than forecast, yet DVE was busy 48.6 us a body (485.9 in ten) and not 44.6. So about 8 us came from elsewhere, and the next part finds about 9 in four groups that ran beside POOL.

**The port: right in kind.** 4 to 5 us were taken on the path. DVE's excess in the renewal alone is 6 times 0.65 and 6 times 0.26, 5.5 us a body, by the groups above. The forecast counted operations with two SBUF inputs alone. The attention's normalisation is stretched as well, at line 867 with one wide input, beside POOL's bias addition (line 1090) and low halves; the gated layer's own has the same operation (changed kernel, 527.2 to 1236.6):

```profile
L867 DVE TENSOR_SCALAR mid_normed<-x_res,mid_att_moments,mid_att_rstd 128x256 f32 x40 | 40.2, 1065 | 0.0
L867 DVE TENSOR_SCALAR mid_normed<-x_res,mid_gru_moments,mid_gru_rstd 128x256 f32 x36 | 12.4, 402 | 0.0
```

With the rows behind it (line 874, 1247 ns against 677) that is 3.8 us a body more. How much of all this lay on the path only the runs can say: 0.8 us a body from moving one of POOL's operations, 2.0 with most of POOL's probabilities gone. The Trainium skill (SBUF — State Buffer, Who interferes with whom) has a DVE operation with two SBUF inputs contend with a POOL operation that reads SBUF, and the renewal in both runs agrees with it. The rival in which the port decides, with 66 us of DVE, did not come.

**Filling and draining: 359 forecast, 389 measured.** Of the mid part's 41 us above the forecast, 17 are the fill, 13 the drain and 11 the bodies. The fill was counted as work in series, in the right order of size. It lacked SP's order (7 to 9 us up to the first gated step, sixth experiment), and it took a projection at 2.6 us where the fill's low clock made it longer. The first of group 1:

```profile
289.77 5.28 PE L61 MATMUL mid_side_ps<-mid_att_hT,w_split 128*128 128x512 f16 x12 [11.35 <-issue]
```

Seven projections of the next groups, up to the first gated step, took 3.6 to 5.3 us, with a granted clock of 0.50 to 0.76 in their own stretches, where their like take 2.76 and 2.79 at full clock: 11 us more, in a part that runs in series. The first gated step came 143.6 us after 247.7, not 130. The drain is 205.6 and not 193: the forecast gave the last step 8 us for its predecessor, and the trace has 9.7 for its rows and 4.0 for the last h. What else fill and drain lacked was not broken down.

**The other rivals.** PE full would have shown a body of 62 and PE busy over 95% in the loop. The changed kernel has 87% (744.25 of 851.10 us), the last experiment's 63.0 us and 95.4% (715.74 of 750). So this rival describes what the design can do, not what the order as written did. "Does not overlap" would have shown few long gaps; the body has many short ones.

**What stays open.** In the last kernel PE still waits 1.2 us a body for the tanh and some 0.8 at `mid_side_ps` for something that the profile calls issue, and slot 1 goes between 23.2 and 24.4 us from body to body. Nothing was tried on that or on the drain.

## What to carry to other kernels

Before two stages are merged, add up the idle time of the limiting engine in both (here 78 us) and the work that goes (69), and set fill, drain and the new waits in the loop against them (123 and 107 us idle). In fixed queues, follow each instruction that waits for a DMA: what is written behind it on its engine waits as well, and that cost 55 to 59 us here with POOL two fifths idle. When an edit of a queue's order brings nothing, compare the slots one by one, since a gain in one and a loss in the next may hide behind an unchanged sum.

## What the hardware showed beyond expectation

- Twenty-four matmuls of 32 rows and 128 columns at four row positions began within 0.44 us, 18 ns apart; 24 of full height take 1.34 us [rows 3].
- A wait of 3.7 us on PE cost 1.3 us more after it ended, as the granted clock fell to 0.69; with waits of at most 1.8 us (second experiment) it stayed at 1.00. Over ten bodies this and the waits for hT (up to 3.6 us) were 20 us of PE time for the same instructions; with the wait for r gone (first experiment) 5 of them were left.
- A DVE operation with two SBUF inputs of 512 columns took 684 ns beside an idle POOL and 1339 on average in the renewal (677 to 1803 over all 96). A wait added to POOL, to keep the two apart, made the kernel 11.5 us faster.
